# A three-stage graph-network kernel: gathered pairs respread over the second layer, and three seams between stages rearranged

**Trace summary.** One profiled execution on the slowest core, in us unless ns is written; L12 is line 12 of the kernel. 1 busy time (PEld: TensorE's weight loads), 2 busy tenths in 40 slices (PEclk: granted clock), 3 DMA queues, 4 the chain that ended last, 5 costly groups with the idle time before them and its releaser, 6 DMA issues.

```text
span 6792.8 us, 137160 instructions
## 1 busy us (share of the span) xinstructions
PE 6268.4 (92%) x36789; PEld 5440.4 (80%) x36790; DVE 3673.3 (54%) x14393; ACT 2510.6 (37%) x4891; POOL 4830.0 (71%) x4908
## 2 busy tenths in 40 slices
PE   4899999999899999799999999999999999999998
PEld 3788888888677777588888888888888888888887
DVE  7788888886223323355555555555555555555554
ACT  4677777776111111123332332333233233323223
POOL 3577777773677777477777777777777777777776
PEclk7899999999999999855555555555555555555555
DMA  6566666666888888533333333333333333333332
GB/s 202 192 226 219 218 222 227 223 218 209 297 305 304 293 294 308 187 94 94 94 94 95 94 95 94 94 94 94 95 94 94 94 94 94 94 95 94 94 94 78
DMA packets 503197, 1068.87 MB, mean 157 GB/s; under 512 B 271118, under 2 KB 363379, under 8 KB 464451
## 3 DMA queue, kind: packets, MB, share of 16 engines
q1 hardware_dynamic: 222526, 597.39, 24.0%
q0 software_dynamic: 207184, 436.93, 23.5%
q10 hardware_dynamic: 73074, 29.50, 1.6%
HBM read 764.45 MB, written 302.13 MB: 157 GB/s over the span
## 4 chain that ended last, share of the span: by engine, by line
POOL 43%; issue 14%; POOLq 0%; DMA 0%; PE 0%; DVE 0%; DVEq 0%; ACT 0%; SPq 0%; ACTq 0%
POOL g_got L2094 43%; POOLq L2090 0%; POOLq L183 0%; DMA g_idx<-idx_dram 0%; PE g_seg L2197 0%; DMA g_got<-rows_p,g_idx 0%; DMA g_x_row<-x_mid 0%; DMA out<-g_row 0%; DVEq L2103 0%; ACT L2221 0%; POOLq L2066 0%; DVE g_sums L2106 0%; SPq L193 0%; DVE g_row L2280 0%; PE g_node L2169 0%
## 5 line engine op out<-in xcount | busy, mean ns | idle before, releaser
L2094 POOL DMA_INDIRECT g_got<-rows_p,g_idx x3125 | 2957.6, 946 | 1021.0 <-issue 1021.0
L2187 PE MATMUL g_edge<-w_edge,g_attr 32*128 32x192 f32 (+2 forms) x7500 | 2360.1, 500 | 31.1 <-DMA g_attr<-in_edge_t 31.1
L2187 PEld LDWEIGHTS g_edge<-w_edge,g_attr 32*128 32x128 f32 x7500 | 2044.9, 327 | 98.5 <-issue 74.9
L2197 PEld LDWEIGHTS g_seg<-g_hot,g_msg 128*97 128x97 f32 x6250 | 1067.2, 280 | 570.4 <-DVE g_sums L2106 343.3
L2287 DVE TENSOR_TENSOR g_got<-g_got,g_edge 128x960 f32<-128x960 f32 x625 | 721.5, 1154 | 1434.3 <-DMA g_got<-rows_p,g_idx 1427.8
L2197 PE MATMUL g_seg<-g_hot,g_msg 128*97 128x32 f32 x6250 | 1143.0, 350 | 263.8 <-DVE g_sums L2106 253.8
L2232 ACT ACTIVATE g_got<-g_got 128x480 f32<-128x480 f32 x625 | 376.5, 602 | 2723.2 <-DVE g_got L2287 2723.2
L1093 POOL DMA_INDIRECT a_z_got<-g_rows,a_z_src x816 | 943.0, 1156 | 268.2 <-issue 230.8
L1049 ACT ACTIVATE blk<-a_build 128x784 bf16<-128x784 f32 x1184 | 966.1, 823 | 420.4 <-PE a_build L1044 418.7
L1444 PE MATMUL a_y<-g,blk 128*128 128x288 bf16 x7252 | 1065.1, 285 | 0.2 <-ACT blk L1049 0.2
L1093 POOL DMA_INDIRECT b_z_got<-g_rows,b_z_src x816 | 772.8, 947 | 402.5 <-issue 214.9
(11 more groups left out here) (297 smaller groups left out, 4351.2 us busy)
## 6 DMA issues: line engine op xcount, KB each, us to landing
blocks_a<-blk SPq DMA_DIRECT2D x148, 1568.0 KB
blk<-blocks_a SPq DMA_DIRECT2D x148, 1568.0 KB
g_got<-rows_p,g_idx POOLq DMA_INDIRECT x3125
g_attr<-in_edge_t SPq DMA_DIRECT2D x625, 80.0 KB, 2.1
g_rows<-g SPq DMA_DIRECT2D x48, 288.0 KB
a_z_got<-g_rows,a_z_src POOLq DMA_INDIRECT x816
b_z_got<-g_rows,b_z_src POOLq DMA_INDIRECT x816, 5.0
rows_p<-b_pre_row ACTq DMA_DIRECT2D x73, 96.0 KB
```

What stands on the lines that cost most here:

```text
L2094: pool.indirect_dma_start(got[:, k, t * pitch:t * pitch + width], None, table, bass.IndirectOffsetOnAxis(idx[:, at:at + 1], axis=0))\
L2187: i = pe.matmul(p_edge[:, RING3[k], a:b], edge[:, k, t * P:(t + 1) * P], w_edge[:, a - first:b - first], start=True, stop=True)
L2197: i = pe.matmul(p_seg[:, 0:WIN], msg[:, k, t, :], hot[:, k, t, :], start=t == 0, stop=t == TPC - 1)
```

**Timings so far.**

| what | value |
|---|---|
| median of 3 runs (lowest to highest) | 6811.24 us (6798.77 to 6814.64) |
| profiled execution, its own time | 6794.83 us |
| profiled execution, span | 6792.8 us |
| busy: PE, PEld, DVE, ACT, POOL | 6268.4, 5440.4, 3673.3, 2510.6, 4830.0 us |
| POOL gathers of the gated pass, busy | 2957.6 us in 3125 issues |
| POOL gathers of the second layer, busy | 772.8 us in 816 issues |

**Reference program.**

```python
h = relu(layernorm(x))
for i in range(2):                                # the two layers
    h_self = h @ W1[i] + b1[i]
    h_nb = h @ W0[i] + b0[i]
    agg = segment_sum(h_nb[src], dst, num_segments=n)
    h = concatenate([h_self, agg], -1) @ W2[i] + b2[i]
    h = h / std(h, -1, ddof=1)
x1 = x + h
h = relu(layernorm(x1))
edge_input = concatenate([h[src], edge_attr], -1)  # the gated pass
messages = gelu(edge_input @ mW1 + mb1) @ mW2 + mb2
gates = sigmoid(gelu(edge_input @ gW1 + gb1) @ gW2 + gb2)
agg = segment_sum(messages * gates, dst, num_segments=n)
h = layernorm(h + gelu(concatenate([h, agg], -1) @ uW1 + ub1) @ uW2 + ub2)
return x1 + (h * ln_g + ln_b)
```

**Change tried.**

1. In the second layer the 17 pairs of a gathered block are spread as 6, 6 and 5 over three dense steps. The five come first: they run in the third step of the block ahead (after matmuls 46 to 86), and their codes are made on VectorE a step ahead. For the first gathered block they run in the very first dense step.
2. The rebuilt part of an adjacency block lies in the buffer of the one-hot codes and no longer in that of the loaded blocks. The wait for its store at the end of the second layer is gone; the semaphore outlives the stage, and SyncE waits for it at the end of the gated pass, against a count that VectorE works out in the preparation.
3. ScalarE issues the 31 weight loads of the preparation in lots of 10, 10 and 11, in the first three steps of its loop instead of all ahead of it; the products of the weights move one step later.
4. `node_terms` has 6 buffers for the rows to be stored instead of 3.
5. The gated pass loads its gather indices in two transfers (25 columns, then 3,100), and the first gather waits for the first alone. TensorE waits for the cleared sums ahead of its first segment matmul instead of ahead of everything.

```diff
@@ -39,7 +39,10 @@
 ZE = ZT * P
-ZRUN, ZRUN2 = (8, 8, 1), (9, 8, 0)
+ZRUN = (8, 8, 1)
+AHEAD, ZSTEP = 5, 6
+Z_AT, AHEAD_AT = (3, 19, 35, 51, 67, 84), (46, 56, 66, 76, 86)
 NBODY = NZ // 2
@@ -679,6 +684,11 @@
                                                   ALU.mult, ALU.add))
+                        dve.tensor_scalar(most[:, 7:8], most[:, 4:5], float(32 - 32 * ND * PARTS), 32.0,
+                                          ALU.mult, ALU.add)
+                        settled(dve.tensor_scalar(most[:, 2:3], most[:, 3:4], float(32 * ND * PARTS), None, ALU.mult))
+                        settled(dve.tensor_tensor(most[:, 5:6], most[:, 2:3], most[:, 7:8], ALU.add))
+                        settled(dve.tensor_copy(rebuilt[:, 2:3], most[:, 5:6]))
@@ -746,8 +756,11 @@
                 def _(act):
-                    for to, of in loads:
-                        act.dma_start(to, of).then_inc(w_in, 16)
+                    def load(first, last):
+                        for to, of in loads[first:last]:
+                            act.dma_start(to, of).then_inc(w_in, 16)
+                    load(0, 10)
                     act.wait_ge(consts, 2)
@@ -813,11 +826,15 @@
                             root(g)
+                        if g == 0:
+                            load(10, 20)
                         if 1 <= g <= GROUPS:
                             relu(g - 1)
+                        if g == 1:
+                            load(20, len(loads))
                         if 2 <= g <= GROUPS + 1:
                             keep(g - 2)
-                        if g == 2:
+                        if g == 3:
                             weights()
@@ -914,12 +931,12 @@
                 left = tmp("left", [P, 2, TERMS, D])
-                own_rows = tmp("own", [P, OWN, TERMS, D])
+                own_rows = tmp("own", [P, STORED, TERMS, D])
                 p_t = own.enter_context(nc.psum_tensor(tag + "t", [P, TSLOTS, TERMS // 2, 512], F32))
                                         "low_done", "own_kept", "rows_out")))
-                own_out = [names(tag + f"own_out{k}")[0] for k in range(OWN)]
+                own_out = [names(tag + f"own_out{k}")[0] for k in range(STORED)]
                 batches = -(-SB // TERMS)
@@ -964,10 +981,10 @@
                                                fresh(rows, b, first, last, 0), ACT.Copy)
-                            if b >= OWN:
-                                act.wait_ge(own_out[b % OWN], 16 * (b // OWN))
+                            if b >= STORED:
+                                act.wait_ge(own_out[b % STORED], 16 * (b // STORED))
                             for rows, first, last in pieces(b):
-                                i = act.activation(spread(own_rows[0:rows, b % OWN, first:last, :]),
+                                i = act.activation(spread(own_rows[0:rows, b % STORED, first:last, :]),
                                                    fresh(rows, b, first, last, 1), ACT.Copy)
@@ -1553,7 +1570,6 @@
                 b_hot = spare[:, TB * WC:TB * (WC + P)].rearrange("p (g e s) -> p g e s", g=TB // SIDE, s=SIDE)
-                part = blk[:, 0, :, :].rearrange("p a c -> p (a c)")[:, 0:SB * PW].rearrange("p (a c) -> p a c", c=PW)
                 p_y = own.enter_context(nc.psum_tensor(tag + "y", [DB, 2, 512], F32))
@@ -1564,6 +1580,9 @@
+                part = z_hot[:, 0:13, :, :].rearrange("p j c s -> p (j c s)")[:, 0:SB * PW]                    .rearrange("p (a c) -> p a c", c=PW)
                 z_in, z_sum, z_row = tmp("z_in", [DB, D]), tmp("z_sum", [DB, D]), tmp("z_row", [DB, D])
@@ -1612,9 +1631,15 @@
-                    first = sum(ZRUN2[0:z[2]])
-                    return list(range(first, first + ZRUN2[z[2]]))
+                    if z is None or z[2] == 2:
+                        return []
+                    return list(range(AHEAD + ZSTEP * z[2], AHEAD + ZSTEP * (z[2] + 1)))
+                def follower(z, chain):
+                    if z is None:
+                        return None if chain else 0
+                    after = 2 * z[0] + z[1] + 1
+                    return after if z[2] == 2 and after < NZ else None
@@ -1632,6 +1657,8 @@
                         if not chain:
+                            sp.wait_ge(part_out, r * (ND * PARTS * 32) + 32)
+                            hold(sp)
                             sp.wait_ge(moved, r + 1)
@@ -1661,8 +1688,6 @@
                                          .rearrange("o p a c -> p (o a) c"), part[:, a:b, :]).then_inc(part_out, 16)
-                        sp.wait_ge(part_out, m * 32 + 64)
-                        hold(sp)
@@ -1752,11 +1777,19 @@
                         at = r * NZ + (2 * z[0] + z[1]) if z else None
-                        if z and z[2] == 0:
-                            z_relative(r, at, 2 * z[0] + z[1], z[0], z[1])
-                        for j in runs(z) if z else []:
+                        for j in runs(z):
                             z_pair(at, j)
+                        def next_pairs():
+                            after = follower((z[0], z[1], 2) if z and z[2] == 1 else z, chain)
+                            if after is None or z and z[2] == 2:
+                                return
+                            z_relative(r, r * NZ + after, after, after // 2, after % 2)
+                            for j in range(AHEAD):
+                                z_pair(r * NZ + after, j)
                         if not chain:
+                            next_pairs()
                             return
@@ -1889,6 +1923,7 @@
                         at = r * NZ + (2 * z[0] + z[1]) if z else None
+                        after = follower(z, chain)
                         for a in range(SB):
@@ -1906,8 +1941,10 @@
                                 make_table(r, i, u)
-                            if z and a % 10 == 9 and a // 10 < ZRUN2[z[2]]:
-                                z_pair(at, runs(z)[a // 10])
+                            if runs(z) and a in Z_AT:
+                                z_pair(at, runs(z)[Z_AT.index(a)])
+                            if after is not None and a in AHEAD_AT:
+                                z_pair(r * NZ + after, AHEAD_AT.index(a))
                             if z and z[2] == 2 and a == 74:
@@ -2088,6 +2125,8 @@
                             pool.wait_ge(free, r * NCHUNK + (c + 1))
+                            if c * TPC == IDX_FIRST:
+                                pool.wait_ge(index_in[1], 16)
                             hold(pool)
@@ -2130,7 +2169,8 @@
                     sp.sem_inc(out_free, CREDIT)
-                    sp.dma_start(idx[:, :], idx_dram).then_inc(index_in, 16)
+                    for a, b in ((0, IDX_FIRST), (IDX_FIRST, NT)):
+                        sp.dma_start(idx[:, a:b], idx_dram[:, a:b]).then_inc(index_in[0 if a == 0 else 1], 16)
                     rounds = rounds_of(sp)
@@ -2150,13 +2190,15 @@
                     left_blocks(sp, [load, store, is_stored])
+                    stored = sp.value_load(rebuilt[0:1, 2:3], min_val=64, max_val=ROUND_MAX * ND * PARTS * 32 + 32)
+                    sp.wait_ge(part_out, stored)
+                    hold(sp)
                 @block.gpsimd
                 def _(pool):
-                    pool.wait_ge(index_in, 16)
+                    pool.wait_ge(index_in[0], 16)
                     gather_rows(pool, table, 2 * D, 2 * D, gathered, z_done)
                 def _(pe):
-                    pe.wait_ge(zeroed, 2)
                     pe.sem_inc(seg_done, CREDIT)
@@ -2190,6 +2232,7 @@
                         def segment(chunk, k, count, body):
+                            pe.wait_ge(zeroed, 2)
                             pe.wait_ge(msg_done, count + 1)
```

More of the change, by code:

```diff
@@ L49 @@
 PADS = ZE
-assert NBODY * 6 + 2 == ND and sum(ZRUN) == ZP
-TERMS, TSLOTS, OWN = 4, 4, 3
+assert NBODY * 6 + 2 == ND and sum(ZRUN) == ZP and AHEAD + 2 * ZSTEP == ZP
+TERMS, TSLOTS, OWN, STORED = 4, 4, 3, 6
 XR = 3
@@ L88 @@
 CREDIT = 5
+IDX_FIRST = 25
 def free_at(count, back):
@@ L124, in gnn @@
         dense_rounds = sb("dense_rounds", [P, 1], I32)
-        rebuilt = sb("rebuilt", [1, 2], I32)
+        rebuilt = sb("rebuilt", [1, 3], I32)
         dst_rel = sb("dst_rel", [P, NCHUNK * TPC])
@@ L181, in gnn @@
         passed = ctx.enter_context(nc.semaphore("passed"))
+        part_out = ctx.enter_context(nc.semaphore("part_out"))
         def hold(eng):
@@ L1002, in _ @@
                 def _(sp):
-                    stored, sent = [0] * OWN, 0
+                    stored, sent = [0] * STORED, 0
                     def terms_out(b):
@@ L1019, in _ @@
                                          .rearrange("(i p) f -> p i f", p=rows),
-                                         own_rows[0:rows, b % OWN, first:last, :]).then_inc(own_out[b % OWN], 16)
-                            stored[b % OWN] += 16
+                                         own_rows[0:rows, b % STORED, first:last, :]).then_inc(own_out[b % STORED], 16)
```

(9 more changed lines are left out.)

**Forecast.** It took TensorE to bound the second layer, with POOL becoming an equal limit, and POOL's gathers to bound the gated pass. Savings of 40, 11, 10 and 3 us, about 64 us together, gave 6747 us; range 6726 to 6776 us.

**After the run.** New time over old: 0.9911, so faster.

The kernel takes 6750.94 us (median of 4 runs, 6741.02 to 6752.98) against 6812.17 us before (also four runs): a ratio of 0.9911, 95% interval 0.9894 to 0.9928, 61.2 us less.

A forecast was written before the change was run, and what follows sets the result against it.

The forecast's parts named there:

- The layer is limited by TensorE waiting for gathered rows, and the spread removes the wait: Second layer: TensorE bound, idle 44.5 us in 66 waits for gathered rows; pairs spread 6, 6, 5 take 40 us off.
- Nine and eight pairs in two steps use rows faster than they are issued: Second layer: a pair costs POOL 2.5 us, but TensorE about 1.5 to 1.8 us with its ten dense matmuls.
- the emptied ring: Second layer: the ring of gathered rows runs dry late in each block; at 6, 6, 5 it covers what is left.
- GpSimd becomes an equal limit: Second layer: 34 gathers at 1.25 us take 42.5 us, as do three steps without waits, so some waits may stay.
- The seam to the gated pass: Between second layer and gated pass: barrier some 8 us earlier without the store wait, plus a short index load; 11 us off.
- the queueing: At the start of the gated pass: the short index load queues behind the store, saving only part of its own 8 us.
- The preparation: Before layer one: ScalarE's first root waits behind its load issues, idling VectorE 20.04 us; 10 us of the 20 come off.
- the edge loads take their time: In the preparation: edge loads and remaining load lots still delay work, so only 10 of the 20 us come off.
- The deeper store ring of `node_terms`: In `node_terms`: it saves short ScalarE waits, but both stores draw near the DMA's limit; 3 us off.
- Collisions with the block loads: Second layer, adverse case: over 1 us lost in each of 74 steps, 74 us against 64 gained, ending at 6821 us.
- the small terms: Outside the second layer: 11 us between it and the gated pass, 10 us in the preparation, 3 us in `node_terms`.

**Why the prediction was right, and where its terms were off.**

The main cause of the measured gain is that the gathers of the second layer no longer stop. With the pairs spread 6, 6, 5 and nothing else changed the kernel took 6750.49 us against 6800.61 us, 0.9928 of it, where the whole change stands at 0.9911; in the traces, from the first to the last dense matmul, the layer fell from 1097.5 to 1053.3 us, 44.2 us, where the traces of the whole change differ by 53.9 us. A stop is here two starts of gathers more than 1.6 us apart, counted with what exceeds the usual 1.25 us.

- **The layer is limited by TensorE waiting for gathered rows, and the spread removes the wait: right, 40 us forecast, 44.0 measured.** GpSimd issues a gather every 1.25 us and needs 42.5 us for the 34 of a block, as long as TensorE needs for three steps. With two limits of equal length a stop of one is lost for both: in all eight traces the layer lasted 29 to 36 us longer than the 816 gathers from first to last start, and these took 1020 to 1068 us. Before, TensorE took all 17 pairs in two steps and then none for 16.5 us; the ring of 17 tiles filled, the gathers stopped for 47.3 us in all, and TensorE paid with 48.7 us of waits later. After, the longest such stretch is 7.2 us, there is no stop, and TensorE's waits for gathers are 5.4 us.
- **"Nine and eight pairs in two steps use rows faster than they are issued": true, but it is the lesser half of the cause.** The forecast named the draw of the full steps and the emptied ring; most of the cost is in the empty step, in which the ring fills up. With 8, 8 and 1 pairs and the odd one at the end of the third step the layer took 1071.7 us; with the same counts and the odd one after matmul 46 of that step, 1057.0 us. The draw of the full steps was the same and the longest time without a pair was halved, from 15.3 to 8.2 us. Such gaps of 16.5 us before cost 47.3 us of stops over 23 blocks, 2.1 us each, and gaps of 15.3 us cost 19.7 us over 22, 0.9 us each; by these two cases stops begin at a gap of about 14.4 us, for this ring of 17 tiles with 4 or 5 of them full when the gap begins.
- **GpSimd becomes an equal limit: right.** The 816 gathers now run back to back, 1020 us at 1.252 us each, so another placing of the pairs should have little left to win in this layer; that is argued from the rate, not run.
- **Crowding the pairs inside a step has a small price.** With 6, 6 and 5 pairs per step kept but taken at every sixth matmul the layer took 1063.5 us against 1053.5. Its gathers took 7.5 us longer, with 7.2 us of stops; 4.0 of these came behind two gaps in which TensorE's granted clock was 0.50 for 3.4 us. How much the bursts cost by themselves was not isolated.
- **The seam to the gated pass: 11 us forecast, 8.3 measured; and its two parts do not add up.** Leaving out the wait for the rebuilt part's store brought the load of the gather indices 6.9 us nearer (8 forecast), but then the load waited behind the store: the first gather came 6.97 us after the load's issue, only 1.5 us sooner than the 8.42 us of the unsplit load before (3 forecast). With the wait alone put back it came 3.26 us after it. The split of the indices is worth 5.2 us alone, the missing wait 3.1 us on top. The forecast saw the queueing and took off too little for it. In the packets of the trace the first index packet starts 3.21 us after its issue, as the store's last packets start; with the wait put back it starts after 0.96 us. The Trainium skill, in DMA: Bandwidth & Descriptors, section "Queues, rings and completion order", says that on each transfer engine the descriptors of one issuing engine's row are consumed in ring order. By that rule a small load issued behind a large store of small pieces has to wait for it, and the 3.21 against 0.96 us agree; the other 1.5 us between 6.97 and 3.26 have no cause shown.
- **The preparation: 10 us forecast, 2.7 measured. This was the term furthest off.** The 20.04 us in which VectorE waited for ScalarE's first root were gone as forecast, but it waited 16.32 us for the edge loads instead, so its work on the edges began only 3.2 us earlier, at 24.00 instead of 27.18 us. The idle time had a second reason hidden behind the first. The 2.7 us are those of the two traces compared here: in the six traces with this part of the change the first layer's first dense matmul came at 225.6 to 229.3 us, in the two without it at 229.4 and 229.7, so the term is worth between nothing and 4 us. Why it scatters is open. The forecast knew that the edge loads take their time and still took half.
- **The deeper store ring of `node_terms`: 3 us forecast, 0.3 measured, and 0.8 lost right behind it.** ScalarE's waits for the stores fell from 11.7 to 5.6 us and its last matmul began 8.9 us earlier (1690.3 against 1699.2), 3.1 of them a lead from before the stage, but the stage ends when its stores have landed, and their last packets ended only 3.6 us earlier, 3.1 of which are that lead (1705.5 against 1709.1): from its first matmul to the next stage's first load it took 55.5 us against 55.8. The gain turned into idle time of TensorE ahead of the second layer, 28.2 us against 22.0.
- **Collisions with the block loads, which the forecast priced at 74 us, did not come.** The DMA share went from 0.83 to 0.92, and TensorE waited for a loaded block only at the layer's start, as before.

The sum came out near because the small terms, forecast at 24 us together, brought 11.3 (2.7, 0.3 and 8.3), while the layer brought 4 more than forecast, and because the timed difference, 61.2 us, is larger than the 53.9 us of the two traces. The interval of the timed ratio, 49 to 72 us, holds both. That the total of 64 us came within 3 us of the measured 61.2 is therefore in part luck; the cause and the size of the largest term were right.

**What to carry to other kernels.**

When a ring between a producer and a consumer has waits on the consumer's side, look at the producer's waits too: if the producer is nearly as slow as the consumer, look for the longest time in which the consumer takes nothing; here one pair in 17 moved into that gap gave back 14.7 us of the 18 to 21 that the uneven placing had cost. Before a wait is counted as a gain, ask what would end last without it; here a 20 us wait hid a 16 us one. A load that heads the next stage and is queued behind a large store on the same queue waits for it, 2.2 us here; making it short was worth 5.2 us, and letting it go ahead of the store was not tried.

**What the runs showed of the hardware that was not expected.**

In the second layer and in the gated pass the indirect gathers keep a very even pace: 816 of them in 1020.2 us, 1.252 us each, at a DMA share of 0.92, with 0.95 us busy and 0.30 us between, the same as in the gated pass at a share of 0.35. Between these two the pace of issue did not depend on how busy the transfers were.

In the first layer it is not so, though the DMA share is only 0.61 there. The same gathers, from the page of the kernel before:

```profile
L1093 POOL DMA_INDIRECT a_z_got<-g_rows,a_z_src x816 | 943.0, 1156 | 268.2 <-issue 230.8
```

They take 1.16 us on average instead of 0.95. In that trace the 692 gathers that lay mostly beside the VectorE instructions which make the codes of the adjacency blocks (`a_m_hot`, `a_b_hot`) took 1.19 us on average, the other 124 took 0.94 us. No run isolates the cause, but the figure of 1.25 us per gather is one of stages without such work on VectorE.

The granted clock of TensorE was 1.00 through nearly the whole second layer at 99% busy, and 0.50 (the 1.2 GHz level) through the gated pass in both kernels; in the kernel before it fell to 0.50 at 2822.8 us, after the layer's dense matmuls had ended at 2819.0 us. In the layer of the kernel after it fell to 0.50 once, for 3.4 us from 2728.2 us on, after 1,003 us in which TensorE was 99% busy at 1.00; in the kernel before, with TensorE 95% busy, it did not fall there. Such short falls came once or twice in four of the seven traces with pairs placed otherwise than in the kernel before, and in three not at all. What decides it is not shown.
